# A routed expert layer: full rows in the slots, worst-case slots by expert, results scattered to the output

## The edit

- A slot row holds 1026 numbers instead of 512: the normalised token, the residual row, one over the softmax sum, and the token's number. Unused slots are blank: zeros and a last number whose bits are beyond all tokens.
- Each expert has four tiles of slots, the most it can need (32 tiles, 16.8 MB, before 11 tiles). A slot is then known without the other experts' counts. The blanks are written by SyncE in blocks 4 to 7 of the first batch.
- The slots of the first three batches are worked out and scattered ahead of the fourth's; the plan of overflow tiles comes behind the slots.
- VectorE makes `y * probability + residual` of each tile from its slot rows, and GpSimd scatters these rows to the output by the row's token number; rows of blanks are beyond the bound and are dropped. The gathers, the last combination and the four stores are gone.
- The slot rows are read until y is stored, so SyncE loads the next tile into the same buffer after the scatter has landed.

```diff
@@ sync
-                if b == 5:
+                if b >= 4:
                     sp.wait_ge(zeroed, 1)
-                    zeros = s2[:, :, :].rearrange("p h k -> p (h k)")[:, 0:D]
-                    for i in range(STEPS):
-                        sp.dma_start(slots_x[i * P:(i + 1) * P, :], zeros).then_inc(xs_zeroed, 16)
+                    for i in range((b - 4) * E * CAP // 4, (b - 3) * E * CAP // 4):
+                        sp.dma_start(slot_tiles[i], x_row[:, NB - 1, :]).then_inc(slots_blank, 16)
...
             with sp.Fori(1, E // 2) as i:
                 for s in range(2):
                     sp.wait_ge(ht_ready, 4 * i + 2 * s - 2)
                     load_up(s, 2 * i + s, up_in[s])
-                    load_slots(s, 2 * i + s, xs_in[s])
+                    sp.wait_ge(y_out[s], 16 * i)
+                    load_slots(s, (2 * i + s) * CAP, xs_in[s])
                     sp.wait_ge(y_ready, 2 * i + s - 1)
                     load_down(s, 2 * i + s, down_in[s])
...
-            for n in range(NB):
-                sp.wait_ge(out_ready, n + 1)
-                sp.dma_start(out[n], yg[:, n, :]).then_inc(stored, 16)
-            sp.wait_ge(stored, NB * 16)
@@ gpsimd
+            def scatter_rows(n):
+                nc.gpsimd.indirect_dma_start(
+                    out=slots, out_offset=bass.IndirectOffsetOnAxis(ap=slot_i[:, n:n + 1].bitcast(U32), axis=0),
+                    in_=x_row[:, n, :], in_offset=None).then_inc(scattered, 16)
+
+            def store_y(s, y):
+                return nc.gpsimd.indirect_dma_start(
+                    out=out_rows,
+                    out_offset=bass.IndirectOffsetOnAxis(ap=xs[s][:, AT_TOKEN:ROW].bitcast(U32), axis=0),
+                    in_=y_sb[y][:, :], in_offset=None, bounds_check=NB * L - 1, oob_is_err=False)
...
             pool.wait_ge(xf_ready, 1)
-            for n in range(NB):
-                nc.gpsimd.indirect_dma_start(
...
+            for n in range(NB - 1):
+                scatter_rows(n)
+            pool.wait_ge(xf_ready, 2)
+            scatter_rows(NB - 1)
+            for k in range(E):
+                pool.wait_ge(y_ready, k + 1)
+                store_y(k % 2, k % 2).then_inc(y_out[k % 2], 16)
...
-            for n in range(NB):
-                nc.gpsimd.indirect_dma_start(
-                    out=yg[:, n, :], out_offset=None, in_=slots_y,
...
@@ vector
+            def slot(n):
+                link(nc.vector.tensor_tensor(oh_idx[:, n, :], oh[:, n, :], counts[:, n, :], ALU.mult))
+                link(nc.vector.tensor_reduce(rank[:, n], oh_idx[:, n, :], AX, ALU.add))
+                nc.vector.tensor_tensor(slot_i[:, n], first_slot[:, n], rank[:, n], ALU.add).then_inc(xf_ready, 1)
...
             dve.wait_ge(pref_done, 2)
+            slot(mine)
...
-                nc.vector.tensor_tensor(y_sb[s % 2][:, :], ps_pv[:, :, :].rearrange("p g l -> p (g l)"),
-                                        b2_sb[s][:, :], ALU.add).then_inc(y_ready, 1)
+                y = y_sb[s % 2][:, :]
+                link(nc.vector.tensor_tensor(y, ps_pv[:, :, :].rearrange("p g l -> p (g l)"), b2_sb[s][:, :], ALU.add))
+                nc.vector.scalar_tensor_tensor(y, y, xs[s][:, AT_RP:AT_RP + 1], xs[s][:, D:2 * D], ALU.mult, ALU.add
+                                               ).then_inc(y_ready, 1)
```

More of the change, by code:

```diff
@@ L30 @@
 OVER = (NB * L - 1) // P
-STEPS = E + OVER
+CAP = OVER + 1
+ROW = 2 * D + 2
+AT_RP, AT_TOKEN = 2 * D, 2 * D + 1
 def program(nc, x, ctx_t, wq, bq, wk, bk, wv, bv, wo, bo, wqkv_t, bqk, bv2, wr, br, w1, b1, w2, b2, out):
@@ L38, in program @@
         heads_d = nc.dram_tensor("local_heads", (NB, H, L, DH), F32, kind="Internal").ap()
-        slots_x = nc.dram_tensor("slots_x", (STEPS * P, D), F32, kind="Internal").ap()
-        slots_y = nc.dram_tensor("slots_y", (STEPS * P, D), F32, kind="Internal").ap()
+        slots = nc.dram_tensor("slots", (E * CAP * P, ROW), F32, kind="Internal").ap()
+        slot_tiles = slots.rearrange("(i p) d -> i p d", p=P)
+        out_rows = out.rearrange("n t d -> (n t) d")
         top = [-(-nc.sbuf_base // 32) * 32]
@@ L70, in program @@
         e_sb = place("e_sb", [P, 2, H * L], F32)
-        spare = place("spare", [P, 5 * 1024], F32)
+        spare = place("spare", [P, 3 * 1024], F32)
         wqkv = place("wqkv", [P, C, 3 * D], F32)
@@ L76, in program @@
         x_sb = place("x_sb", [P, NB, D], F32)
+        x_row = place("x_row", [P, NB, ROW], F32)
         xn = place("xn", [P, D], F32)
@@ L105, in program @@
         rz2 = place("rz2", [P, H], F32)
-        mean_all = place("mean_all", [P, NB], F32)
-        rstd_all = place("rstd_all", [P, NB], F32)
         logits = place("logits", [P, NB, E], F32)
@@ L133, in program @@
         b2_sb = [over(f"b2_{i}", [P, D]) for i in range(3)]
-        xs = [over(f"xs_{i}", [P, D]) for i in range(3)]
+        xs = [over(f"xs_{i}", [P, ROW]) for i in range(3)]
         y_sb = [over(f"y_{i}", [P, D]) for i in range(2)]
@@ L137, in program @@
         h_t = over("h_t", [P, J, P])
-        xf = over("xf", [P, NB, D])
-        yg = over("yg", [P, NB, D])
         oh = over("oh", [P, NB + 1, E])
@@ L144, in program @@
         r_b = over("r_b", [P, NB, E])
+        over_n = over("over_n", [P, E])
         over_cum = over("over_cum", [P, 2, E // 2 + E])
-        over_off = over("over_off", [P, E])
         by_i = over("by_i", [P, OVER, E])
@@ L150, in program @@
         first_slot = over("first_slot", [P, NB])
-        beyond = over("beyond", [P, NB])
-        moved = over("moved", [P, NB])
         esum = over("esum", [P, NB])
@@ L155, in program @@
         maxl = over("maxl", [P, NB])
-        rp = over("rp", [P, NB])
-        plan = over("plan", [P, 4])
-        plan_i = over("plan_i", [P, 4], I32)
+        turn = over("turn", [P, 1])
+        by_tile = over("by_tile", [P, OVER, E])
+        plan = over("plan", [P, 2 * OVER + 1])
+        plan_i = over("plan_i", [P, 2 * OVER + 1], I32)
         def bank(name, shape):
@@ L175, in program @@
         masks, consts_set = sem("masks"), sem("consts_set")
-        zeroed, xs_zeroed = sem("zeroed"), sem("xs_zeroed")
-        y_zeroed = sem("y_zeroed")
+        zeroed, slots_blank = sem("zeroed"), sem("slots_blank")
         dve_own, pool_own = sem("dve_own"), sem("pool_own")
@@ L205, in program @@
         o_w_in, o_xs_in = sem("o_w_in"), sem("o_xs_in")
-        gathered = [sem(f"gathered{n}") for n in range(NB)]
-        out_ready, stored = sem("out_ready"), sem("stored")
+        rows_ready = sem("rows_ready")
         block = es.enter_context(nc.Block())
@@ L295, in load_slots @@
             def load_slots(s, i, arrived):
-                sp.dma_start(xs[s][:, :], slots_x[i * P:(i + 1) * P, :] if isinstance(i, int)
-                             else slots_x.rearrange("(i p) d -> i p d", p=P)[i]).then_inc(arrived, 16)
+                sp.dma_start(xs[s][:, :], slot_tiles[i]).then_inc(arrived, 16)
             sp.wait_ge(v_done, NB * T)
@@ L307, in _ @@
             load_slots(0, 0, xs_in[0])
-            load_slots(1, 1, xs_in[1])
+            load_slots(1, CAP, xs_in[1])
             sp.wait_ge(plan_ready, 1)
-            n_over = sp.value_load(plan_i[0:1, OVER:OVER + 1], min_val=0, max_val=OVER)
+            n_over = sp.value_load(plan_i[0:1, 2 * OVER:2 * OVER + 1], min_val=0, max_val=OVER)
             with sp.If(n_over > 0):
@@ L315, in _ @@
                 load_down(2, e, o_w_in)
-                load_slots(2, E, o_xs_in)
+                tile = sp.value_load(plan_i[0:1, OVER:OVER + 1], min_val=0, max_val=E * CAP - 1)
+                load_slots(2, tile, o_xs_in)
             with sp.Fori(1, E // 2) as i:
@@ L331, in _ @@
                     load_down(2, e, o_w_in)
-                    load_slots(2, i + E, o_xs_in)
-            for n in range(NB):
-                sp.wait_ge(out_ready, n + 1)
-                sp.dma_start(out[n], yg[:, n, :]).then_inc(stored, 16)
-            sp.wait_ge(stored, NB * 16)
+                    sp.wait_ge(y_out[0], i * 16 + 16 * (E // 2))
+                    tile = sp.value_load(plan_i[0:1, bass.ds(i + OVER, 1)], min_val=0, max_val=E * CAP - 1)
+                    load_slots(2, tile, o_xs_in)
         @block.gpsimd
@@ L397, in _ @@
             split_low(0, 0)
-            nc.gpsimd.memset(s2[:, :, :], 0.0).then_inc(zeroed, 1)
+            nc.gpsimd.memset(x_row[:, NB - 1, 0:AT_TOKEN], 0.0)
+            nc.gpsimd.memset(x_row[:, NB - 1, AT_TOKEN:ROW], 2.0).then_inc(zeroed, 1)
             nc.gpsimd.memset(kd[:, :, :], 0.0).then_inc(kd_zeroed, 1)
             split_low(0, 1)
[L403 to L407, removed]
             batch(0, 0)
@@ L414, in _ @@
             inverse_root(3 * NB - 1)
-            pool.wait_ge(xs_zeroed, 16 * STEPS)
-            pool.wait_ge(y_zeroed, 16)
-            pool.wait_ge(xf_ready, 1)
-            for n in range(NB):
-                nc.gpsimd.indirect_dma_start(
[L422 to L430, removed]
+            def scatter_rows(n):
```

(94 more changed lines are left out.)

## What the kernel has to compute

```python
x = x + xattn(layernorm(x), ctx, ctx, ...)      # 16 heads of 32
x = x + local_attn(layernorm(x), ...)
x = x + ffn(layernorm(x), ...)

def ffn(x, Wr, br, W1, b1, W2, b2):             # E = 8, D = 512, H = 1024
    tokens = x.reshape(-1, d)                   # 512 tokens
    probs = softmax(tokens @ Wr + br)
    expert = argmax(probs)
    max_prob = probs[expert]
    h = relu(tokens @ W1[expert] + b1[expert])
    out = h @ W2[expert] + b2[expert]
    return out * max_prob
```

## Baseline

| what | before |
|---|---|
| median of 3 runs | 874.06 us |
| the profiled execution: its time / its span | 876.33 us / 874.7 us |
| TensorE busy | 775.6 us (89%) |
| chain, 723 to 841 us: up, transposes, down of one expert | 7.14, 0.44, 6.87 us |
| chain, issue of the four scatters: first and last start | 712.13, 716.09 us |
| chain, y of the overflow tile (L880) | 857.85 us, for 0.70 us |
| DMA engines from 755 to 812 us | 0.97 busy, 343 GB/s |
| DMA engines from 0 to 700 us | 0.18 busy, 60 GB/s |

### Its profile

How to read it: one execution, slowest core, us unless ns; L and a number is a source line. 1 busy time by engine, 2 the same in 40 slices (tenths; PEclk the granted TensorE clock), 3 DMA queues, 4 the chain that set the end, 5 groups by cost and what they waited for, 6 DMA issues and landing times.

```text
span 874.7 us, 20654 instructions
## 1 busy us (share of the span) xinstructions
PE 775.6 (89%) x7936; PEld 638.3 (73%) x7936; DVE 439.6 (50%) x861; ACT 408.3 (47%) x2102; POOL 176.3 (20%) x141
## 2 busy tenths in 40 slices
PE   5999999999999899999989999999657419999992
PEld 4888888887888788778978887889525217777760
DVE  6556645564766546467554645856422731212121
ACT  1555768763776575557756835867520100000000
POOL 5122234221222232112222302232110020000002
PEclk9999999999999999999998999999858658999997
DMA  8163200100100201001020000011055129999603
GB/s 285 54 223 112 90 26 26 51 25 7 44 26 27 52 28 47 2 25 51 26 51 27 26 25 26 26 49 27 1 187 222 24 71 331 344 342 345 238 12 108
DMA packets 40014, 81.06 MB, mean 93 GB/s; under 512 B 12528, under 2 KB 12528, under 8 KB 39920
## 3 DMA queue, kind: packets, MB, share of 16 engines
q1 hardware_dynamic: 38320, 74.52, 24.8%
q0 software_dynamic: 1600, 5.24, 1.7%
HBM read 70.58 MB, written 9.18 MB: 91 GB/s over the span
## 4 chain that ended last, share of the span: by engine, by line
PE 73%; DVE 6%; ACT 3%; issue 2%; DMA 2%; POOL 1%; POOLq 0%; DVEq 0%; ACTq 0%
PE ps_proj L950 18%; PE ps_proj L964 15%; PE ps_s L1152 8%; PE ps_pv L1163 7%; PE ps_s L978 7%; PE ps_pv L992 6%; PE ps_m L1028 4%; ACT e_sb L453 3%; PE ps_m L1011 2%; PE ps_m L1034 2%; PE ps_m L1043 1%; DVE kd L638 1%; DVE z L665 1%; PE ps_m L1017 1%; PE ps_m L1052 1%
## 5 line engine op out<-in xcount | busy, mean ns | idle before, releaser
L453 ACT ACTIVATE e_sb<-ps_s,nmax 128x128 f32<-128x128 f32 x1024 | 358.4, 402 | 209.8 <-DVE nmax L593 209.8
L453 ACT ACTIVATION_READ_ACCUMULATOR e_sb<-ps_s,nmax 128x1 f32 x1024 | 247.8, 242 | 0.0
L593 DVE TENSOR_REDUCE nmax<-ps_s 128x4 f32<-128x512 f32 x256 | 159.1, 685 | 64.8 <-PE ps_s L978 64.6
L370 POOL TENSOR_TENSOR v_scaled<-v_raw,rz 128x512 f32<-128x512 f32 x64 | 68.0, 1062 | 458.0 <-DVE rz L598 307.4
L950 PE MATMUL ps_proj<-ctx_hi,wk_hi 128*128 128x256 f32 x512 | 149.5, 292 | 3.6 <-POOL ctx_lo L361 3.5
L950 PE MATMUL ps_proj<-ctx_lo,wk_hi 128*128 128x256 f32 x512 | 145.5, 284 | 0.0
L950 PE MATMUL ps_proj<-ctx_hi,wk_lo 128*128 128x256 f32 x512 | 145.4, 284 | 0.0
L964 PE MATMUL ps_proj<-wv_hi,ctx_hi 128*128 128x512 f32 x256 | 106.9, 418 | 0.0
L950 PEld LDWEIGHTS ps_proj<-ctx_hi,wk_hi 128*128 128x128 f32 x512 | 98.8, 193 | 7.2 <-POOL ctx_lo L361 3.9
L964 PE MATMUL ps_proj<-wv_lo,ctx_hi 128*128 128x512 f32 x256 | 100.7, 393 | 0.0
L964 PE MATMUL ps_proj<-wv_hi,ctx_lo 128*128 128x512 f32 x256 | 100.5, 393 | 0.0
(11 more groups left out here) (146 smaller groups left out, 763.1 us busy)
## 6 DMA issues: line engine op xcount, KB each, us to landing
w<-in_w SPq DMA_DIRECT2D x18, 2048.0 KB, 9.1
ctx_raw<-in_ctx_t SPq DMA_DIRECT2D x32, 512.0 KB, 3.3
wqkv<-in_wqkv_t SPq DMA_DIRECT2D x1, 3072.0 KB, 15.0
slots_x<-s SPq DMA_DIRECT2D x11, 256.0 KB, 4.3
b<-in_b SPq DMA_DIRECT2D x9, 256.0 KB, 10.4
xs<-slots_x SPq DMA_DIRECT2D x9, 256.0 KB, 8.2
slots_y<-y POOLq DMA_DIRECT2D x9, 256.0 KB, 6.9
wkv_raw<-in_wk SPq DMA_DIRECT2D x1, 1024.0 KB, 5.7
```

The costliest lines, as they stand in the source:

```text
L370: nc.gpsimd.tensor_tensor(out=v_scaled[:, t % 2, :].rearrange("p (h d) -> p h d", d=DH), in0=v_raw[:, t % 4, :].rearrange("p (h d) -> p h ...
L453: last = nc.scalar.activation(e_sb[:, t % 2, h * L:(h + 1) * L], ps_s[k][:, g, :], ACT.Exp, bias=nmax[:, t % 2, h:h + 1], scale=1.0, accum ...
L593: nc.vector.tensor_reduce(nmax[:, t % 2, :].rearrange("p (g k) -> p k g", k=G)[:, k, :], ps_s[k][:, :, :], AX, ALU.max, negate=True).then_ ...
```

## Timing with the edit

New time over old: 1.015, so slower.

The kernel after takes 890.05 us (median of 4 runs, 884.23 to 893.03) against 875.72 us (4 runs) for the kernel before: ratio 1.015, 95% interval 1.009 to 1.021, so it is slower, where 871 us (861 to 890) was forecast. The profiled execution has a span of 888.4 us, before 874.7 us.

A forecast was written before the change was run, and what follows sets the result against it. Serial stretches before and after the experts, with TensorE running without a gap between, were taken to bound the kernel: 874 - 5 (start) - 10.5 (end) + 13 (expert steps) = 871.5, predicted as 871 us, range 861 to 890.

The forecast's parts named there:

- That the blank rows, 16.8 MB, cost nothing in the first batch: First batch: blank rows, 16.8 MB instead of 2.9 MB, go out where the DMA engines have room, adding nothing.
- Router to first expert input: Serial stretch after attention: fewer scatters remain after the count, first input ready near 716 instead of 721.50, about 5 us less.
- 2.7 us for the last scatter: Before the first expert's load: the one remaining scatter takes 2.7 us, after a 0.9 us wake-up.
- The new stall of the expert steps: Expert loop: 8.3 us from down's end to refill against an up of 7.14; 2.1 us six times, 13 us.
- 1 us more for queues that are not quite empty: Expert loop: an allowance of another 1 us per step, since the queue is almost, not fully, drained when the load begins.
- The loaded latencies of the kernel before: Expert steps: with queues nearly full, a store took 6.9 and a slot load 8.2 us before the change.
- The way to slower that was named: Expert loop: loaded store and load latencies persist, 17 us against 7.14, about 918 us; half gives 888; chance of slower 0.27.
- The end, 10.5 us less: Tail after the last y: multiply-add, wake-up and one scatter replace store, gathers, combination and output store; end near 864, not 874.7.

## Looking back

### Why the prediction was wrong

The forecast was 871 us (861 to 890), within 1% of before; measured was 890.05 us, 14.3 us over before. The main cause of the miss is that the widened slot rows are slow to write, because they lie packed in DRAM, 4104 bytes apart, where seven of eight start off a multiple of 64 bytes and share these 64 with the row before. With rows of 4160 bytes, which all start at multiples of 64, the same kernel took 876.1 us instead of 890.05. The slower time as a whole has two causes: these slow rows, and the new wait of the slot loads for the store, which was forecast. With both taken away (4608-byte rows and four slot-row buffers) the kernel took 863.0 us against 876.5 us of the kernel before.

- **That the blank rows, 16.8 MB, cost nothing in the first batch, because the DMA engines have room there.** This step failed; it cost 10.5 us in the profiled execution, the largest single part of the miss. The room was judged by an average (0.18 busy over 700 us), and no rate was worked out; the 2048-byte blanks had run at up to 399 GB/s. The engines moved 225 to 246 GB/s while busy all the time; at that rate the blanks and the three context loads among them, 18.4 MB, need 75 to 82 us, and the four blocks from 64.6 to 137 us last 72. The next context load landed after 16.57 us instead of 3.3; TensorE stood still for 6.2 us and then lost 2.4 us more at a granted clock of 0.50. With the same blanks spread over all batches the last logits came at 705.6 us, as before (706.1), and the time was 882.6 us. With rows starting at multiples of 4608 bytes the wait was gone as well, at 12% more bytes.
- **Router to first expert input, "about 5 us less".** The order was right: the slots are known 2 us earlier and three scatters are out of the way. But it counted 2.7 us for the last scatter, from 2048-byte rows. It took 7.47 us, and the gain was 1.3 us. The slow rows are the reason again: at 4608 bytes the scatter took 3.46 us and the stretch 11.2 us, which is 5.3 us less than before, as forecast. One cause thus made both misses, 10.5 and about 4 us; the overflow tile's step (last point) is most of the rest.
- **The new stall of the expert steps: 1.1 us from the loop, 1 us more for queues that are not quite empty, six times, 13 us.** The mechanism held: the eight steps took 12.7 us more. The loop is down, y, multiply-add, scatter, load, and only the up runs beside it. Its terms add up to 8.2 us (8.3 was written), which still gives 1.1. The other 1 us was a guess, and its closeness is partly luck: six steps of 16.3 to 17.5 us, instead of 14.45, make 13.6 us, and the first up was 0.9 us shorter than before. With four buffers, so that a load waits for the store of four experts back, the step fell to 14.45 us and the time to 874.9 us. The loaded latencies of the kernel before (6.9 and 8.2 us) did not come back, since the weight loads wait behind the same store: store and load took 2.6 to 3.7 and 3.4 to 3.6 us. The way to slower that was named, these latencies at half strength, gives 888 us and so comes near the measured time, but by a wait that did not happen; that is chance.
- **The end, 10.5 us less.** From y of the overflow tile to the end it was 10.3 us less. Not counted was the overflow tile's own step, 2.2 us longer: the multiply-add of the eighth expert stands ahead of it (0.76), and its up took 8.88 us instead of 7.41, at a granted clock of 0.80.

The Trainium skill's page "DMA: Bandwidth & Descriptors", section "How a descriptor splits into AXI transactions", says that on trn2 a transaction starts at a multiple of 256 bytes, so that a descriptor which starts elsewhere pays for the bytes below it. Taken over to these writes, that rule costs a 4104-byte row at most 7 beats of 32 bytes on 129, and a 4160-byte row at most 6 on 130, an estimate of 5% for either. The runs here differ from it both ways: with the engines busy throughout (68 to 78 us), packed rows of 4104 bytes went at 240 GB/s against 407 for 4104 bytes at a pitch of 4608, and rows of 4160, most of which start off 256 too, went at 407 as well. The measurement decides. What the memory does with such a row no run here shows.

### What to carry to other kernels

When a record grows by a few numbers, look at what its row pitch becomes: two extra floats behind 4096 bytes made seven of eight packed rows start off a multiple of 64 bytes in DRAM, and writes with the engines busy fell from 407 to 240 GB/s; pad the pitch, to a multiple of 64 bytes at least. Price bulk background writes against the transfers that have a deadline in the same queue, by the busiest stretch and not by an average over the span. And when a buffer starts to be read later than before (here slot rows, until y is stored), work out the loop from its last reader to its refill at once: if it is longer than the work that runs beside it, add a buffer.

### What the runs showed of the hardware that was not expected

- How rows lie in DRAM decides their write rate. From 68 to 78 us, with the DMA engines busy throughout, it was 418 GB/s at a pitch of 4608 bytes, 407 at 4160, 407 when 4104 bytes are written at a pitch of 4608, and 240 and 222 at a pitch of 4104, with rows 4104 and 4160 bytes apart in SBUF. Single loads of the same packed rows showed no such loss: 513 KB landed in 3.5 us, 576 KB at the aligned pitch in 3.7. Whether 32 bytes would be enough wasn't tried, nor whether it is the start that counts or the 64 bytes that two rows share.
- Short waits in the expert steps could cost clock. With 4608-byte rows and only two buffers in turn TensorE waited 3.15 us for a load, and the down that followed took 8.58 us instead of 6.88, at a granted clock of 0.81 over the stretch:

```profile
795.00:804.00 9.00, 9.00 (x23) 4.20 (x22) 0.94 (x2) 0.00 (x0) 0.00 (x0) 0.81 1.03 390
```

  Another, after a wait of 2.62 us, took 8.01 us. That is 2.8 of the 5.8 us by which the steps of that kernel were longer than those of the kernel after; a wait of 3.16 us in the same kernel kept the full clock, one of 2.14 us in the kernel with the spread blanks lost it, and with four buffers no down did. What decides between them stays open.
